# Low-rank stage with ranks on partitions, routing weights by a selecting product, half one's keys on ScalarE, and another order

**Profile.** The page is one execution under the profiler, slowest core; times in us unless marked ns, Lnnn a source line. Parts: engine busy times, 40 slices in busy tenths (PEclk is TensorE's granted clock), DMA queues, the critical chain, the costliest instruction groups (busy, mean ns, idle before and its releaser), DMA issues.

```text
span 146.1 us, 3023 instructions; the slowest of 8 cores (144.9 to 146.1 us)
## 1 busy us (share of the span) xinstructions
PE 139.4 (95%) x1143; PEld 107.7 (74%) x1144; DVE 89.9 (62%) x211; ACT 75.9 (52%) x141; POOL 38.8 (27%) x56
## 2 busy tenths in 40 slices
PE   6997999899889999899999999999999999999993
PEld 2585899667557576655565686668999999999991
DVE  6667778739648998677997576344536578222121
ACT  3356326781870353767667944753121979264330
POOL 6200111900054608174112601830610070000000
DMA  4899700880000000000000090000000000011002
GB/s 123 161 272 336 226 4 0 251 315 10 4 4 0 7 0 0 4 6 3 0 4 0 6 265 26 4 0 4 0 0 0 4 0 0 0 41 36 0 2 72
DMA packets 4896, 8.01 MB, mean 55 GB/s; under 512 B 849, under 2 KB 3089, under 8 KB 4882
## 3 DMA queue, kind: packets, MB, share of 16 engines
q1 hardware_dynamic: 4736, 7.68, 17.6%
q10 hardware_dynamic: 146, 0.14, 0.3%
HBM read 7.23 MB, written 0.53 MB: 53 GB/s over the span
## 4 chain that ended last, share of the span: by engine, by line
PE 74%; DVE 5%; issue 1%; ACT 1%
PE bank L374 24%; PE double L374 9%; PE bank L583 7%; PE bank L381 6%; PE double L562 6%; PE double L543 6%; PE double L465 3%; PE double L539 3%; PE bank L513 3%; DVE top L1170 3%; PE bank L396 2%; DVE ks L1132 2%; PE bank L619 1%; PE bank L617 1%; PE bank L503 1%
## 5 line engine op out<-in xcount | busy, mean ns | idle before, releaser
L1170 DVE TENSOR_REDUCE top<-double 128x2 f32<-128x768 f32 (+3 forms) x22 | 24.2, 1124 | 5.9 <-PE double L543 5.7
L935 ACT ACTIVATE pt<-double 128x1024 f32<-128x1024 f32 (+1 forms) x24 | 20.6, 882 | 9.1 <-PE double L562 9.1
L1269 DVE TENSOR_TENSOR g_lo<-g,g_hi 128x258 fp32r<-128x258 f32 (+1 forms) x16 | 7.7, 489 | 15.8 <-ACT g_hi L986 13.6
L825 POOL TENSOR_SCALAR_AFFINE_SELECT pt<-pt 128x512 f32<-128x512 f32 x16 | 10.2, 644 | 19.8 <-ACT pt L935 19.8
L780 POOL TENSOR_TENSOR w_lo<-w_raw,w_hi 128x512 fp32r<-128x512 f32 x8 | 10.1, 1278 | 19.7 <-ACT w_hi L853 18.9
L374 PE MATMUL bank<-tT_hi,w_hi 128*128 128x258 f32 (+1 forms) x48 | 14.0, 292 | 0.0
L374 PE MATMUL bank<-tT_lo,w_hi 128*128 128x258 f32 (+1 forms) x48 | 13.6, 283 | 0.0
L374 PE MATMUL bank<-tT_hi,w_lo 128*128 128x258 f32 (+1 forms) x48 | 13.5, 282 | 0.0
L583 PE MATMUL bank<-pt,va 128*32 128x256 f32 (+1 forms) x192 | 11.6, 351 | 0.0
L543 PE MATMUL double<-ks,qs 64*128 64x128 f32 (+3 forms) x64 | 10.9, 388 | 0.0
L562 PE MATMUL double<-qs,ks 64*128 64x256 f32 (+1 forms) x96 | 10.7, 311 | 0.0
(11 more groups left out here) (193 smaller groups left out, 363.3 us busy)
## 6 DMA issues: line engine op xcount, KB each, us to landing
w_raw<-in_w SPq DMA_DIRECT2D x1, 2048.0 KB, 11.3
x_raw<-in_x SPq DMA_DIRECT2D x3, 512.0 KB, 9.2
lw_raw<-in_lw SPq DMA_DIRECT2D x1, 1024.0 KB, 7.0
x_raw<-in_x SPq DMA_DIRECT2D x2, 256.0 KB, 5.0
wqk_in<-in_wqk SPq DMA_DIRECT2D x1, 512.0 KB, 9.4
w_in<-in_w SPq DMA_DIRECT2D x1, 512.0 KB, 9.8
out_h<-outT SPq DMA_DIRECT2D x2, 129.0 KB, 3.1
ws_sb<-in_ws SPq DMA_DIRECT2D x1, 256.0 KB, 4.0
```

Of the source, the lines that this page charges most:

```text
L825: G.affine_select(out=tiles, in_=tiles, compare_op=ALU.is_ge, fill=0.0, base=0, pattern=[[0, 2], [0, 2], [1, P]], channel_multiplier=-1).t ...
L935: A.activation(pt[:, u % PT_SLOTS, :, 0:n], ps[:, :, 0:n], ACT.Exp, scale=DK ** -0.5).then_inc(free, 1)
L1170: V.tensor_reduce(dst, ps[:, :, 0:w * n].rearrange("p e (s n) -> p e s n", s=w), AX_X, ALU.max).then_inc(free, 1)
L1269: V.tensor_tensor(g_lo[:, slot, 0:n], g[:, slot, 0:n], g_hi[:, slot, 0:n].bitcast(F32), ALU.subtract).then_inc(g_lo_ready, 1)
```

**Old kernel.**

| what | before |
|---|---|
| median of 3 runs | 147.57 us (147.14 to 161.12) |
| the profiled execution, its own time | 147.88 us |
| its span on the slowest core | 146.1 us (cores 144.9 to 146.1) |
| granted TensorE clock | 1.0 on seven cores, 0.997 on one |
| busy: PE / PEld / DVE / ACT / POOL | 139.4 / 107.7 / 89.9 / 75.9 / 38.8 us |
| chain that ended last | PE 74%, DVE 5%, ACT 1%, issue 1% |

**Computes.**

```python
h = einsum('bhid,oi,od->bho', x, weighted_sum, weight)          # tokens, 512 x 256 a row
h = concatenate([cls_tok, h], axis=1)
h = h + attn(layernorm(h))                                      # 16 heads of 16
# attn: for each batch row Q, K, V = x @ WQ, x @ WK, x @ WV; causal softmax(QK/4) V @ WO
# ffn, on x = layernorm(h); S = 513, H = 256, E = 8 experts of rank R = 64, F = 1024, K = 2
logits = einsum('bsh,he->bse', x, router_w) + router_b
routing_weights = softmax(logits)
mask = sum(one_hot(top_k(routing_weights, 2)))
mw = routing_weights * mask
t = einsum('bsh,ehr->bser', x, w1)
t = t * mw[..., None]
mixed = einsum('bser,erf->bsf', t, w2)
out = einsum('bsf,fh->bsh', gelu(mixed), lin2_w) + lin2_b
h = h + out
```

**Modification.** The product with w1 is turned round: w1 is the stationary operand and z2T the moving one, so t comes out with ranks on partitions and 258 (half zero) or 256 tokens as columns, in four chunks of 128 ranks; in half zero each chunk is a step of its own, in half one two chunks are one step. ScalarE copies t to t_all. mw is split into a high and a low part (mw_parts), both are transposed by TensorE to 16 rows (mwT, copied by ScalarE), and a product with column, a matrix of zeros and ones, sets the sum of both on the 64 partitions of each expert. VectorE multiplies t by it, ScalarE writes the high part, VectorE the low one. KEYS_ON_ACT moves from the stacked keys of half zero to those of half one. WEAVE is another order of all steps. Left out of the diff are semaphores and the tables that send a step to its function.

```diff
@@ -45,7 +45,8 @@
 TOK_FIRST = [next(d for pair, d in TOK_ORDER if pair == q) for q in range(2)]
 TOK_LAST = [[d for pair, d in TOK_ORDER if pair == q][-1] for q in range(2)]
 EARLY = 8
-KEYS_ON_ACT = tuple((i, 0) for i in range(PAIRS))
+CHUNKS = (tuple((c,) for c in range(NC)), tuple((c, c + 1) for c in range(0, NC, 2)))
+KEYS_ON_ACT = tuple((i, 1) for i in range(PAIRS))
 FILLS = 20
 LOW_ON_DVE = (0,)
 RAW_ON_DVE = (0, 2, 4, 6)
@@ -73,12 +74,13 @@
 
 def onward(p):
 
-    tiles = (0, 1, CLS) if p == 0 else (2, 3)
-    return [("att", p), ("wo", p), ("z2", p), ("zt2", p), ("router", p)] + [("w1", p, t) for t in tiles] + [("tt", p, t) for t in tiles]
+    units = range(len(CHUNKS[p]))
+    return [("att", p), ("wo", p), ("z2", p), ("zt2", p), ("router", p)] + [("w1", p, u) for u in units] + [("mwt", p)] + [
+        ("weigh", p, u) for u in units] + [("rest", p, u) for u in units]
 
 MAX = [[max_units(2 * p, hh) + max_units(2 * p + 1, hh) + [("shift", p, hh)] for hh in range(2)] for p in range(2)]
 STREAMS = {
-    "k": [("zeros",), ("consts2",), ("consts3",)],
+    "k": [("zeros",), ("consts2",), ("consts3",), ("columns",)],
     "W": [("warm", i) for i in range(len(WARM))],
     "z": [("fill", i) for i in range(FILLS)],
     "p": [("spread", 0), ("spread", 1)],
@@ -112,10 +114,11 @@
     "f": [("lin", 0, f) for f in range(NF)] + [("store", 0)] + [("lin", 1, f) for f in range(NF)] + [("store", 1)],
 }
 WEAVE = """
-kWWkkwwwpw pyxyWxyxzz teWtteWnht tnltetnnth Nzhlqhqlqq szsNlizNzs zNmimmQQlz
-sumShzSzMA elMmMvMlhm aMzmQmAMQi hMMvSMuSac MAcAAUzMaa McAaaaAMaa aAMaaBaaaa
-MBaaabBaMb aMBMhaBaUB zbbBbbbBca BBbbbbbaaa BbbBlBaaBb bbBbBbaabb bbbbbbbrbd
-zlhbrrrbbd rbrrgghrbf gfglgbbfgg fbffgfgfgf gggffgffgg fffzfzzzzf z
+kWzkkwwpwy ptwxWyxyxe ennhWhztnW ttthttWlne Ntqlqqzszz NNlsNqhmlm QQzszSzsQS
+zhihzlMhMi mMvmMMuzmQ eAmlhiMamM mvScAuMAcM SzaAcAaaMz MaUaMzAzaM AaaaAaalBz
+aMaaMaaaBa abBMbaMMBa aBUBbbbbBc bBaBBbbbkb baaBaaBlBa aBbBaabBaa bbabbabaab
+bbblbbbbbr bhdbbrrrbd rbrrggbgbb fgfbfbbbfh ggrgggggfg fffgffggfl ffgffzffzf
+zz
 """
 
 def schedule():
@@ -232,9 +237,10 @@
             [("x_hi", [P, DD, 2, S], F32R), ("x_lo", [P, DD, 2, S], F32R), ("wtok_hi", [P, DD, 2, D], F32R), ("wtok_lo", [P, DD, 2, D], F32R)],
             [("w2_hi", [P, NC, F], F32R), ("w2_lo", [P, NC, F], F32R), ("lw_hi", [P, NF, D], F32R), ("lw_lo", [P, NF, D], F32R)])
 
-        tm, tT_hi, tT_lo, aT, cmp1, cmp2, wqk_in, wqk_hi, wqk_lo, wv_in, wv_hi, wv_lo, zT_hi, zT_lo = overlay(
-            [("tm", [P, 3, NE * RK], F32), ("tT_hi", [P, 2, NC, WIDE], F32R), ("tT_lo", [P, 2, NC, WIDE], F32R),
-             ("aT", [P, HT, HALF], F32), ("cmp1", [P, 3, NE, NE], BF16), ("cmp2", [P, 3, NE, NE], BF16)],
+        t_all, tT_hi, tT_lo, aT, cmp1, cmp2, column, mwT, mw_parts, wqk_in, wqk_hi, wqk_lo, wv_in, wv_hi, wv_lo, zT_hi, zT_lo = overlay(
+            [("t_all", [P, NC, WIDE], F32), ("tT_hi", [P, 2, NC, WIDE], F32R), ("tT_lo", [P, 2, NC, WIDE], F32R),
+             ("aT", [P, HT, HALF], F32), ("cmp1", [P, 3, NE, NE], BF16), ("cmp2", [P, 3, NE, NE], BF16),
+             ("column", [P, NE, RK], F32R), ("mwT", [P, WIDE], F32R), ("mw_parts", [P, 3, 2, NE], F32R)],
             [("wqk_in", [P, HT, 2 * D], F32), ("wqk_hi", [P, HT, 2 * D], F32R), ("wqk_lo", [P, HT, 2 * D], F32R),
              ("wv_in", [P, HT, D], F32), ("wv_hi", [P, HT, D], F32R), ("wv_lo", [P, HT, D], F32R),
              ("zT_hi", [P, HT, P + S], F32R), ("zT_lo", [P, HT, P + S], F32R)])
@@ -309,8 +316,7 @@
         SHIFTS = [s for s in SCHEDULE if s[0] == "shift"]
         BACKS = [s for s in SCHEDULE if s[0] == "back"]
 
-        SPLITS = [("zct",), ("zt", 0), ("zt", 1), ("z2c",), ("zt2", 0)] + [("tt", 0, t) for t in (0, 1, CLS)] + [("zt2", 1)] + [
-            ("tt", 1, t) for t in (2, 3)]
+        SPLITS = [("zct",), ("zt", 0), ("zt", 1), ("z2c",), ("zt2", 0), ("zt2", 1)]
         SPLITS.sort(key=SCHEDULE.index)
 
         F_HALF = NF // 2
@@ -620,19 +626,33 @@
                                        start=False, stop=(k == HT - 1), skip_group_check=True)
                 ins.then_inc(full, 1)
 
-            def w1_step(p, t):
-                i = 2 if t == CLS else t % 2
-                ps, full = general.use(pe, ("w1", p, t))
-                for k in range(HT):
-                    ins = three(ps[:, :], ((z2T_hi, w1_hi), (z2T_hi, w1_lo), (z2T_lo, w1_hi)),
-                                lambda a: a[:, k, i * P:(i + 1) * P], lambda b: b[:, k, :], k == 0, k == HT - 1)
+            def w1_step(p, u):
+                n = columns(p)
+                ps, full = general.use(pe, ("w1", p, u))
+                for i, c in enumerate(CHUNKS[p][u]):
+                    for k in range(HT):
+                        ins = three(ps[:, i * n:(i + 1) * n], ((w1_hi, z2T_hi), (w1_hi, z2T_lo), (w1_lo, z2T_hi)),
+                                    lambda a: a[:, k, c * P:(c + 1) * P], lambda b: b[:, k, 0:n], i == 0 and k == 0, k == HT - 1)
                 ins.then_inc(full, 1)
 
-            def tt(p, t):
-                general.taken(pe, ("w1", p, t))
-                i, n = (2, 2) if t == CLS else (t % 2, P)
-                transposes(general, ("tt", p, t), [
-                    (lambda ps, c=c: ps[:, c * n:(c + 1) * n], tm[0:n, i, c * P:(c + 1) * P]) for c in range(NC)])
+            def mwt(p):
+
+                pe.wait_ge(mw_ready, LESS.index(("router", p)) + 1)
+                pieces = [(lambda ps, i=i: ps[0:2 * NE, i * P:(i + 1) * P], mw_parts[:, i, :, :].rearrange("p h e -> p (h e)").bitcast(F32)) for i in range(2)]
+                if p == 0:
+                    pieces.append((lambda ps: ps[0:2 * NE, HALF:WIDE], mw_parts[0:2, 2, :, :].rearrange("p h e -> p (h e)").bitcast(F32)))
+                transposes(general, ("mwt", p), pieces)
+
+            def weigh(p, u):
+
+                n = columns(p)
+                pe.wait_ge(columns_set, 1)
+                general.taken(pe, ("mwt", p))
+                ps, full = general.use(pe, ("weigh", p, u))
+                for i, c in enumerate(CHUNKS[p][u]):
+                    ins = T.matmul(ps[:, i * n:(i + 1) * n], column[:, 2 * c:2 * c + 2, :].rearrange("p e r -> p (e r)"), mwT[:, 0:n],
+                                   start=(i == 0), stop=True, skip_group_check=True)
+                ins.then_inc(full, 1)
 
             def seed(p):
 
@@ -656,9 +676,9 @@
                 if f == 0:
                     for w in range(4, 4 + NC):
                         pe.wait_ge(w_split[w], w_count(w))
-                    for t in half_tiles(p) + ((CLS,) if p == 0 else ()):
-                        general.taken(pe, ("tt", p, t))
                 for c in range(NC):
+                    if f == 0:
+                        pe.wait_ge(rest_ready, RESTS.index(("rest", p, next(u for u, cs in enumerate(CHUNKS[p]) if c in cs))) + 1)
                     ins = three(ps[:, 0:n], ((w2_hi, tT_hi), (w2_hi, tT_lo), (w2_lo, tT_hi)),
                                 lambda a: a[:, c, f * P:(f + 1) * P], lambda b: b[:, p, c, 0:n], c == 0, c == NC - 1)
                 return ins
@@ -952,9 +972,23 @@
                 act.wait_ge(less_ready, LESS.index(("router", p)) + 1)
                 A.activation(lg[:, 1, 0:n, :], lg[:, 1, 0:n, :], ACT.Exp).then_inc(lexp_ready[p], 1)
 
-            def tt(p, t):
-                i, n = (2, 2) if t == CLS else (t % 2, P)
-                part_high(("tt", p, t), tT_hi[:, p, :, P * i:P * i + n], lambda ps: ps[:, 0:NC * n].rearrange("p (c t) -> p c t", c=NC))
+            def w1_step(p, u):
+                if p:
+                    act.wait_ge(rest_ready, RESTS.index(("rest", 0, NC - 1)) + 1)
+                n, c = columns(p), CHUNKS[p][u]
+                copy(("w1", p, u), t_all[:, c[0]:c[-1] + 1, 0:n], lambda ps: ps[:, 0:len(c) * n].rearrange("p (c t) -> p c t", c=len(c)))
+
+            def mwt(p):
+                if p:
+                    for u in range(len(CHUNKS[0])):
+                        general.taken(act, ("weigh", 0, u))
+                n = columns(p)
+                copy(("mwt", p), mwT[0:2 * NE, 0:n], lambda ps: ps[0:2 * NE, 0:n])
+
+            def weigh(p, u):
+                general.taken(act, ("weigh", p, u))
+                n, c = columns(p), CHUNKS[p][u]
+                A.activation(tT_hi[:, p, c[0]:c[-1] + 1, 0:n], t_all[:, c[0]:c[-1] + 1, 0:n], ACT.Copy).then_inc(weighed, 1)
 
             def slot_used(p, f):
 
@@ -1246,19 +1280,30 @@
                 step(V.reciprocal(lsum[:, 0:n], lsum[:, 0:n]))
                 step(V.tensor_tensor(less, less, over(lsum), ALU.mult))
                 step(V.scalar_tensor_tensor(out=mw[:, 0:n, :], in0=rank[:, 0:n, :], scalar=2.0, in1=less, op0=ALU.is_lt, op1=ALU.mult))
-
-            def w1_step(p, t):
-                i = 2 if t == CLS else t % 2
-                if p:
-                    general.written(dve, ("tt", 0, i))
-                ps, free = general.written(dve, ("w1", p, t))
```

(44 more changed lines are left out.)

**Effect.** Slower: a run takes 1.4% more time than it did.

The changed kernel takes 149.38 us (median; 149.27 to 149.46). The ratio to the kernel before is 1.0137, with a 95% interval of 1.0109 to 1.0166: about 2 us slower, clear of noise. A ratio here leaves out executions in a slower state that any of these kernels can fall into: two of the four of the kernel before beside it, near 161 us, are such, so its plain median of 154.31 us is not the reference.

The account below looks back on a forecast made before the run. The prediction took TensorE to bound the kernel from the end of the token stage on. 147.57 us less 2.2 (TensorE's low-rank work) and 0.2 (keys) gave about 145.1 us, with 143.0 to 148.0 for 8 times in 10.

Parts of the forecast that it names:

- the sum is one of TensorE's own work: From the token stage's end: TensorE bounds, busy all 12.00 us at full granted clock, if the other engines keep up.
- the 2.2 us forecast: Low-rank stage, both halves: TensorE loses about 2.2 us of work through shorter w1 products and fewer transposes.
- The w1 products: Low-rank stage: half zero's 2.92 and 1.60 us become 2.88, 1.64 less; half one's 2.92 becomes 2.88.
- The transposes: Weighted tiles, transposes replaced by fewer plus selecting matmuls: half zero about 1.2 to 0.8 us, half one 0.88 to 0.22 + 0.48.
- ScalarE: right that it fits: Half zero's low-rank stretch: copies and high parts add some 2.4 us, 9.5 of 12 busy, fitting with little slack.
- The keys: Half one's keys leave VectorE, where one took 0.76 us on the chain; half zero's return: 0.2 us net gain.
- The way to the other side: Low-rank hand-over, about 1.8 us unfilled per half: 3.6 us back, 149.0 us; only slower by over 2% got a chance, 0.09.

**Why the prediction was wrong.**

It gave 145.1 us with 143.0 to 148.0, a gain of 2.4 us; the measured 149.38 us is a loss of about 2 us and outside the range.

**The main cause.** The loss comes from the new order of the steps and what it does to TensorE's clock and start, not from the new low-rank stage. The attention's first product (qk, which makes queries and keys) came at 23.8 us on the mean of the cores, not 22.3. At 44 us the granted clock fell to 0.5 (1.2 GHz) for 3.4 us on four of the eight cores, which cost each of them 1.45 us (63.4 against 61.9 us from qk to half zero's router product). And the attention itself, with a steady clock, took 1.1 us longer (61.9 against 60.8). With the token stage's order put back and one product of zeros moved to where the clock fell, and all else as changed, the kernel took 147.94 us against 147.77 before: ratio 1.0007, interval 0.9987 to 1.0028. The attention's 1.1 us stays there, and it uses up what the stage gains. How the loss divides between start and fall is open. With the zero product alone moved, the ratio was 1.0104 (1.0052 to 1.0157) beside 1.0149 (1.0084 to 1.0214) of the changed kernel, and falls still came in two of five executions. By that the late start would be the larger part; between the slowest cores of the two traced executions it is 0.6 us and the fall 1.45.

**The step that failed: "the sum is one of TensorE's own work", at the full granted clock.** It read both from one stretch late in the kernel before, and took the new order as neutral: the sum has no term for it. TensorE at full busy share says nothing of the pace of its products: it was busy for 3.97 of the 4 us before the fall and for all 4 in it, at 22 matmuls instead of 28. The order before led up to its first real products with seven products of zeros in a row; the new one has fewer and a gap of 0.55 us there. The kernel before with the new order, the new place of the keys and the old low-rank stage has the fall at 44 us too, on two cores, so it goes with the order and not with the stage. An order is therefore part of what sets the clock, and the new one was a change of its own, with a price larger than the stage's gain.

**The stage's gain was half of the 2.2 us forecast.** Between half zero's router product and the last product of lin, the last stage, it was 1.2 us. The w1 products went from 7.3 to 6.2 us, not from 7.4 to 5.8: an unbroken row of 258-column products goes at 0.12 us each, but after every break the second one comes 0.20 to 0.22 us behind the first, and half zero's 24 narrow products stand in three rows where 18 wide ones stood in two. The transposes were to give 0.6 us more; in fact they took 2.15 us and their replacements 2.1. A pair of selecting products between scores took 0.44 and 0.62 us, not 2 x 0.12. By shape, the groups in half zero's stage, before:

```profile
L374 PE MATMUL bank<-w_hi,z2T_hi 128*128 128x512 f32 x6 | 2.6, 427 | 0.0
L381 PE MATMUL bank<-ident,tm 128*128 128x128 f32 x8 | 1.3, 279 | 0.0
```

and after:

```profile
L380 PE MATMUL bank<-z2T_hi,w_hi 128*128 128x258 f32 x8 | 2.5, 319 | 0.0
L380 PE MATMUL bank<-z2T_lo,w_hi 128*128 128x258 f32 x8 | 2.3, 283 | 0.0
L653 PE MATMUL bank<-mwT,column 128*128 128x258 f32 x4 | 1.2, 345 | 0.0
```

The kind that opens each row reads 319 ns in the mean, the kind that follows it 283, and the selecting products, alone between scores, 345: a mean tells who stands behind a break.

**ScalarE: right that it fits, its load put too high.** It was to go from 7.14 to some 9.5 of 12 us in the stretch of half zero's low-rank stage without holding TensorE up. At the same place of the stage it is 8.96, so 1.8 us came instead of 2.4; the 9.56 us of 85 to 97 us belong to a stretch that begins 3 us earlier in the work. TensorE shows no wait from the router to the end.

**The keys: right in sign, too small.** 0.2 us was counted. With half zero's keys back on ScalarE, in place of half one's, the stretch from qk to router takes 63.2 us instead of 61.9, so the move is worth 1.3 us in the new order. The 1.1 us that the attention loses over the kernel before stand after that gain.

**The way to the other side** was named as a bare hand-over in both halves (TensorE waiting for the longer chain from the routing weights to the weighted t), 149.0 us; the forecast and its 3.6 us add up to 148.7. The measured time is near that by accident: in the changed kernel nothing of it is bare. It exists, though: with the new stage in the old order TensorE waited 0.9 us for the weighted t in half zero, and 1.1 and 0.3 us in half one, where the last stage took 2.1 us more, for 150.40 us in all. So part of the new order is the stage's own price.

**Open.** The token stage's old order was not run without the moved zero product, so whether it alone would also end the fall is not known. The late start has two parts that were undone together: the clock that rises later, and the zero products between the two groups of token products. Inside the changed kernel the clock's part shows: where the first eight token products took 1.9 us (core 3) qk began at 22.9, where they took 3.15 (core 1) at 24.15. What sets the attention's 1.1 us is not shown: three products of zeros fewer in it saved 0.1 us. What brings the fall on is not shown either, only that it goes with the order. And the end of the kernel is longer where no core falls: 4.1 to 4.75 us behind the last lin on six cores with the zero product moved, 3.2 to 3.5 in the changed kernel, which gives part of a fall's price back.

**What to carry to other kernels.**

When a change comes with another order of work, cost the order by itself: mark four or five products that exist in both, and compare the stretches between them core by core. The slowest core decides, so a clock fall on any one core counts, whatever the mean of the cores; look at the granted clock and at the pace of a known product on every core before a busy share is read as work. Products of zeros can be part of what holds the clock: move them with the same care as real ones, and count every execution's clocks, not the traced one's alone. And short rows of products pay for each break, so price them by the start of the next one, not by the pace of a long row.

**What the runs showed of the hardware that was not expected.**

- The clock can fall with TensorE at 3.97 of 4 us busy. Core 0 and core 1 of the changed kernel ran the same products within 0.02 us of each other from 40 to 44 us and only one fell, so the trace of one core can miss it. With one product of zeros behind the narrow ones all eight stayed up in the traced execution, but in two of the other four executions cores had mean clocks down to 0.968 and 0.916.
- A fall can last: 3.4 us at 44 us in the changed kernel, 13.7 us with half zero's keys back on ScalarE, 20 us with the values' products moved ahead of the eight narrow ones.
- The last store of 128 KB took 3.4 us to land where a neighbouring core ended its last lin 0.2 us apart, and 2.2 us where it ended 1.3 us apart; that the neighbour is the cause was not tested.
- There is a third level. In the traced execution with the token stage's order put back and one zero product moved, core 3 has 0.82 on the mean from 14 to 28 us, and still that kernel was level with the one before:

```profile
14.00:28.00 14.00, 13.67 (x107) 12.73 (x105) 10.69 (x28) 5.04 (x11) 3.37 (x5) 0.82 0.51 136
```

The Trainium skill, page "TensorE: Matmul & The Clock Gate", section "Seeing it yourself", tells of a current limiter that takes a die to 13/16 of the clock (0.8125) once three of its cores run dense matmuls; the 0.82 of this row is close to that figure. That the whole die goes together is not what this execution shows: two cores of that die show it (mean clocks 0.980 over the span) and two do not (1.000 and 0.999), while all four of the other die do (0.987 to 0.991).
